# The first feed-forward layer of a two-layer graph kernel, interleaved with the graph layers on either side of it

### What is the reference?

```python
x = x + _L0_gnn_ref(_layernorm(x), adj, weight, bias, node_w, edge_w)   # one head, N = 2048
x = x + _L0_ffn_ref(_layernorm(x), gate_w, thr_w, fc1_w, lora_A, lora_B, fc2_w)
x = x + _L1_gnn_ref(_layernorm(x), adj, Wks, Wqs, Wvs, Wo)              # 8 heads of 64
x = x + _L1_ffn_ref(_layernorm(x), expert_weights, expert_biases, mixer_w, mixer_b)

def _L0_ffn_ref(x, ...):                       # 4 experts, rank 16
    gates = softmax(x @ gate_w.T); thr = sigmoid(x @ thr_w.T) / 4
    w = relu(gates - thr); w = w / sum(w)      # where the sum is 0, by 1
    hidden = relu(einsum('ni,ehi->neh', x, fc1_w))
    lo = einsum('neh,ehr->ner', hidden, lora_A)
    return einsum('ne,ned->nd', w, einsum('neo,edo->ned', einsum('ner,ero->neo', lo, lora_B), fc2_w))
```

### Which lines change?

The norm of the feed-forward layer is taken apart into groups of two tiles: groups 0 to 3 are normalised, transposed and split within the last rows of the first graph layer, groups 4 to 7 within the first hidden pieces, where one bank of PSUM is kept for them. The gate logits, the product of `lora_B` and `fc2`, the gates' small operations, the split of the next weights and the last two row outputs of the graph layer are spread over hidden pieces in the same way; the norm of the next layer is spread over the last pieces, the values and the first projections. The `keep_clock` products of these two norms are gone. Hidden pieces have three banks and three f32 buffers in place of four, `LOW_LAG` is 3, `XT` of this layer and several buffers lie elsewhere, and 7 tiles of values come ahead of the projections. The first row of maxima waits for two of the four last stores, the third row for the others.

```diff
+            def transpose_group(f, g, bank):
+                it, s = g // 2, g % 2
+                pe.wait_ge(xn_ready[s], 2 * (f * QT + it + 1))
+                for k in range(KD):
+                    for r in range(2):
+                        at = (2 * k + r) * P
+                        last = pe.transpose(PS[bank][:, at:at + P], xn_area(f, it)[s][:, r, k * P:(k + 1) * P], identf[:, :])
+                last.then_inc(xn_transposed[s], 1)
...
                     edge_scores(2 * it + 2 + s, range(NCH))
+                    if it == HT - 3 and s == 1:
+                        for g in range(0, 2):
+                            transpose_group(1, g, 4 + g)
+                    if it == HT - 2 and s == 0:
+                        for g in range(2, 4):
+                            group_split(1, g - 2)
+                            transpose_group(1, g, 2 + g)
                     edge_output(it, s)
-            for s in range(2):
-                edge_output(HT - 1, s)
-            pe.wait_ge(x_ready, 1)
...
-            transpose_nodes(1, narrow_products(2, E * D, E + 1))
...
-            LOW_LAG = 2
+            LOW_LAG = 3
...
+            for g in range(4):
+                group_split(1, g)
+                logits(g)
+            for i in range(2):
+                hidden(i)
+            for s in range(2):
+                edge_output(HT - 1, s)
+
+            for i in range(2, STEPS0):
+                if i == 2:
+                    pe.wait_ge(o_read[0], HT + 1)
+                hidden(i)
+                if i >= LOW_LAG:
+                    adapter(i - LOW_LAG)
+                if 5 <= i < 9:
+                    second_product(i - 5)
+                if 4 <= i < 8:
+                    g = i
+                    if g == 4:
+                        pe.wait_ge(o_read[1], HT + 1)
+                    else:
+                        group_split(1, g - 1)
+                    transpose_group(1, g, 7)
+                if 5 <= i < 9:
+                    if i == 8:
+                        group_split(1, 7)
+                    logits(i - 1)
+                if 15 <= i < 19:
+                    gates_transposed(i - 15)
+                if i in (19, 22, 28):
+                    expert_outputs((19, 22, 28).index(i))
+                if 28 <= i < 32:
+                    g = i - 28
...
+                    transpose_group(2, g, 7)
...
-            pe.wait_ge(x_ready, 2)
-            transpose_nodes(2)
...
+            group_split(2, 0)
+            pe.wait_ge(hid_ready, STEPS0 + 1)
+            values(0)
+            adapter(STEPS0 - 1)
...
+            values(1)
+            expert_outputs(NCH - 1)
+            for t in range(2, V_FIRST):
+                values(t)
+            pe.wait_ge(x_ready, 1)
+            for n in range(4):
+                project(n)
+                if n >= 2:
+                    group_split(2, n + 2)
+                transpose_group(2, n + 4, 4 + n % 2)
...
@@ vector @@
-            layernorm(1)
...
+            for i in range(2, STEPS0):
+                if 5 <= i < 9:
+                    nodes_low(1, i - 1, 7)
+                if i in (17, 19, 27):
+                    gated((17, 19, 27).index(i))
+                if 29 <= i < 32:
+                    nodes_low(2, i - 29, 7)
+                hidden_low(i)
+                if i == 2:
+                    reciprocals(1, 1)
...
+                if i == 9:
+                    gate_shift()
+                if 11 <= i < 15:
+                    gates(i - 11)
+                if i in (16, 18, 22):
+                    low = second_low((16, 18, 22).index(i))
+                if i in (20, 23, 29):
+                    experts_added((20, 23, 29).index(i))
+                if i in (21, 22, 24, 25, 30, 31):
+                    n = (21, 22, 24, 25, 30, 31).index(i)
+                    experts_stats(n // 2, n % 2)
+                if i == 25:
+                    variances(0)
+                if i == 26:
+                    reciprocals(2, 0)
...
             def row_maxima(t):
-                if t == 0:
-                    for stored_pair in qk_stored:
+                if t in (0, 2):
+                    for stored_pair in qk_stored[t:t + 2]:
                         dve.wait_ge(stored_pair, 32 * H // 4 + 1)
```

More of the change, by code:

```diff
@@ L152, in cast @@
             return 7
-        PNh, PNl = ([area(40 + 4.5 * s + 2.25 * part, 9 * P // 2, F16) for s in range(3)] for part in range(2))
+        PNh, PNl = ([area(at + 2.25 * part, 9 * P // 2, F16) for at in (49, 44.5, 40)] for part in range(2))
         PAh, PAl = ([area(at + 4 * part, N // 2, F16).rearrange("p (j q) -> p j q", j=NT) for at in (113.5, 0, 8, 53.5)] for part in range(2))
@@ L257, in gnn_moe_program @@
         LAG = SLOTS
+        PROJECTIONS = [(0, q, c) for c in range(NCH) for q in range(2)]
+        PROJECTIONS += [(pair, q, c) for pair in range(1, H // 2) for q in range(2) for c in range(NCH)]
+        STEPS0 = NCH * E * KD
         V_STEPS = 3
@@ L360, in _ @@
                 h, i = t // NT, t % NT
+                if t == LAG:
+                    for stored_pair in qk_stored:
+                        sp.wait_ge(stored_pair, 32 * H // 4 + 1)
                 if h >= 1 and i in (1, 2, 3):
@@ L389, in _ @@
             for first in (hid_ready, hid_low):
-                pool.sem_inc(first, 4)
+                pool.sem_inc(first, 3)
             nc.gpsimd.memset(identf[:, :], 0.0).then_inc(ident_zero, 1)
@@ L409, in _, with clear_own_block @@
             pool.wait_ge(consts_ready, 1)
-            for t in range(NT):
+            def clear_own_block(t):
                 own_block = MASK[:, t, t * P:(t + 1) * P]
@@ L413, in _ @@
                 nc.gpsimd.tensor_tensor(own_block, own_block, not_eye[:, :], ALU.mult).then_inc(eye_cleared, 1)
-            pool.wait_ge(x_ready, 1)
-            nc.gpsimd.memset(BT, 0.0).then_inc(zeroed, 1)
+            for t in range(NT - 2):
+                clear_own_block(t)
+            for s in range(2):
+                pool.wait_ge(mask_ready[s], HT + 1)
             nc.gpsimd.memset(LA, 0.0).then_inc(zeroed, 1)
             nc.gpsimd.memset(LAS[:, :, 1, 1, :], 0.0).then_inc(zeroed, 1)
+            nc.gpsimd.memset(BT, 0.0).then_inc(zeroed, 1)
+            for t in range(NT - 2, NT):
+                clear_own_block(t)
             def row_parts(t):
@@ L422, in row_parts @@
                 pool.wait_ge(row_exp, t + 1)
+                if t == 1:
+                    for stored_pair in qk_stored[2:]:
+                        pool.wait_ge(stored_pair, 32 * H // 4 + 1)
                 cols = slice(cast(t) * P, turned(t) * P)
@@ L469, in transpose_nodes @@
                     pe.wait_ge(w_high, SPLITS[W_OF[f]])
[L470 to L481, removed]
+                for g in range(2 * QT):
+                    pe.wait_ge(xl_ready[g % 2], f * QT + g // 2 + 1)
+                    transpose_group(f, g, g % 2)
+                    keep_clock(3)
+                    if beside is not None and g >= 2:
+                        beside(g - 2)
                 for s in range(2):
@@ L545, in narrow_products, with second_product, hidden, adapter @@
                 return pair_of_tiles
-            transpose_nodes(1, narrow_products(2, E * D, E + 1))
[L549 to L553, removed]
-            LOW_LAG = 2
[L559 to L567, removed]
+            logits = narrow_products(2, E * D, E + 1)
+            def second_product(n):
+                if n == 0:
+                    pe.wait_ge(small_in, 16 * (2 + 1 + E))
+                for o in range(n * KD, (n + 1) * KD):
+                    last = pe.matmul(PS[3][0:ER, 0:D], BT[:, o, :], FC2[:, o, :], start=(o == 0), stop=(o == E * KD - 1),
+                                     skip_group_check=True)
+                if n == E - 1:
+                    last.then_inc(m_product, 1)
+            LOW_LAG = 3
+            def hidden(i):
+                c, o = i // (E * KD), i % (E * KD)
+                pe.wait_ge(hid_ready, i + 1)
+                split_product(PS[4 + i % 3][:, :], lambda a, k: w[a][:, k, o * P:(o + 1) * P],
+                              lambda bb, k: xt[bb][:, k, c * C:(c + 1) * C]).then_inc(hid_psum, 1)
+            def adapter(i):
+                c, o = i // (E * KD), i % (E * KD)
+                pe.wait_ge(hid_low, i + 4)
+                if i == 0:
                     pe.wait_ge(m_copied, 1)
                     pe.wait_ge(zeroed, 3)
-                elif o == 0 and c == 1:
-                    pe.wait_ge(gt_ready, NCH)
-                elif o == 0:
+                elif o == 0 and c >= 2:
                     pe.wait_ge(low_ready, c)
@@ L585, in expert_outputs @@
                         n = 2 * s + r
-                        last = pe.matmul(PS[2 + s][:, r * D:(r + 1) * D], LOWT[:, n * P:(n + 1) * P], MM, start=True, stop=True)
+                        last = pe.matmul(PS[2 + s][:, r * D:(r + 1) * D], LOWT[c % 2][:, n * P:(n + 1) * P], MM, start=True, stop=True)
```

(284 more changed lines are left out.)

279 lines of the change are left out of this document (100 added, 179 removed).

### Where does the old version spend its time?

The page is one execution under the profiler, slowest core; times in us unless marked ns, Lnnn a source line. Parts: engine busy times, 40 slices in busy tenths (PEclk is TensorE's granted clock), DMA queues, the critical chain, the costliest instruction groups (busy, mean ns, idle before and its releaser), DMA issues.

```text
span 1085.9 us, 28553 instructions
## 1 busy us (share of the span) xinstructions
PE 1027.9 (95%) x11238; PEld 670.9 (62%) x11238; DVE 847.4 (78%) x2798; ACT 732.7 (67%) x834; POOL 379.3 (35%) x289
## 2 busy tenths in 40 slices
PE   6989999897989988999999999999999999779998
PEld 3547666673544435777777777777777777765443
DVE  6556566653576558999999999999999999587777
ACT  4565564435555458999999999999999999444000
POOL 1200000000000025666666666666666666200000
PEclk9999999998999999999999999999999999999999
DMA  4098999750001626999999999989999899500000
GB/s 179 9 244 197 209 190 210 117 131 1 1 1 78 227 84 117 163 159 168 164 171 165 161 174 154 183 157 167 170 158 179 158 160 169 140 1 1 24 30 25
DMA packets 389077, 141.11 MB, mean 130 GB/s; under 512 B 373944, under 2 KB 379728, under 8 KB 386640
## 3 DMA queue, kind: packets, MB, share of 16 engines
q1 hardware_dynamic: 388944, 139.29, 67.1%
HBM read 36.48 MB, written 10.49 MB: 43 GB/s over the span
## 4 chain that ended last, share of the span: by engine, by line
PE 56%; DVE 6%; issue 5%; ACT 3%; DMA 0%; POOL 0%; DVEq 0%; POOLq 0%
PE banks L683 14%; PE banks L456 12%; PE banks L668 9%; PE banks L654 9%; PE banks L655 9%; PE banks L724 1%; DVE arena L1313 1%; PE banks L462 1%; ACT arena L914 1%; PE banks L659 1%; DVE RMX L1303 1%; DVE X L1395 1%; DVE arena L1288 1%; PE banks L477 1%; DVE arena L1346 0%
## 5 line engine op out<-in xcount | busy, mean ns | idle before, releaser
L1303 DVE CUSTOM_DVE_ANT_0 arena<-banks,MASK 128x512 f32<-128x512 f32 x512 | 332.0, 687 | 20.5 <-issue 20.5
L430 POOL TENSOR_TENSOR arena<-arena 128x1152 f16<-128x1152 f32 x128 | 305.2, 2384 | 79.8 <-ACT arena L922 79.8
L456 PE MATMUL banks<-arena 128*128 128x512 f16 (+3 forms) x1584 | 311.8, 349 | 10.1 <-DVE arena L1288 5.0
L914 ACT ACTIVATE arena<-arena,RNEG 128x2048 f32<-128x2048 f32 x128 | 256.9, 2007 | 30.1 <-DVE RNEG L1309 30.1
L456 PEld LDWEIGHTS banks<-arena 128*128 128x128 f16 x1584 | 141.5, 98 | 167.9 <-DVE arena L1288 9.5
L683 PEld LDWEIGHTS banks<-arena 128*128 128x128 f16 x6144 | 196.5, 98 | 30.0 <-issue 4.8
L683 PE MATMUL banks<-arena 128*128 128x64 f16 x6144 | 201.4, 194 | 4.0 <-DMA arena<-arena 4.0
L654 PE MATMUL banks<-arena 128*128 128x512 f16 x512 | 194.2, 379 | 0.0
L655 PE MATMUL banks<-arena 128*128 128x512 f16 x512 | 194.0, 379 | 0.0
L1313 DVE TENSOR_TENSOR arena<-banks,arena 128x896 f16<-128x896 f32 x128 | 138.4, 1081 | 5.2 <-ACT arena L931 5.2
L668 PEld LDWEIGHTS banks<-identf,arena 128*128 128x128 f32 x896 | 95.8, 140 | 50.3 <-issue 50.0
(11 more groups left out here) (147 smaller groups left out, 912.2 us busy)
## 6 DMA issues: line engine op xcount, KB each, us to landing
arena<-adj SPq DMA_DIRECT2D x16, 1024.0 KB, 6.9
qk_scratch<-arena SPq DMA_DIRECT2D x16, 512.0 KB, 3.5
arena<-qk_scratch SPq DMA_DIRECT2D x48, 128.0 KB, 3.7
arena<-arena SPq DMA_TRANSPOSE x288, 3.7
arena<-qk_scratch SPq DMA_DIRECT2D x16, 256.0 KB, 4.1
arena<-w_ffn SPq DMA_DIRECT2D x1, 2056.0 KB, 7.8
X<-x SPq DMA_DIRECT2D x2, 1024.0 KB, 7.3
y<-X SPq DMA_DIRECT2D x16, 128.0 KB, 1.7
```

What stands on the lines that cost most here:

```text
L430: nc.gpsimd.tensor_tensor(PNl[t % 3][:, cols], PF[t % 3][:, cols], PNh[t % 3][:, cols], ALU.subtract).then_inc(row_low, 1)
L456: last = pe.matmul(ps, left(a, k), right(b, k), start=(n == 1), stop=(n == 3 * KD), skip_group_check=True)
L914: act.activation(PF[t % 3], PF[t % 3], ACT.Exp, bias=RNEG[:, t % 4:t % 4 + 1], accum_out=RSUMS[:, t % 8:t % 8 + 1]).then_inc(row_exp, 1)
L1303: dve.tensor_tensor_reduce(out=PF[t % 3][:, cols], in0=PS[n][:, :], in1=MASK[:, i, cols], scale=1.0, scalar=-3e38, op0=ALU.add, op1=ALU.ma ...
```

### How fast was the old version?

| | |
|---|---|
| time, median of 3 | 1086.09 us |
| profiled execution: time, span | 1087.69 us, 1085.9 us |
| TensorE busy | 1027.9 us (95%) |
| VectorE busy | 847.4 us (78%) |
| ScalarE busy | 732.7 us (67%) |
| GpSimd busy | 379.3 us (35%) |

### What was predicted before the run?

TensorE was taken to bound the kernel, with both norms wholly on the path: at most 35 us saved, against new waits of 9 to 10 us, gave 1060.5 us, between 1052 and 1070 us.

### Faster or slower?

New time over old: 0.9748, so faster.

The changed kernel takes 1059.72 us (median of 4, 1058.13 to 1060.05), the kernel before 1086.81 us in the same comparison: a ratio of 0.9748, 95% interval 0.9736 to 0.9761, or 27.1 us less. The profiled execution has a span of 1058.2 us against 1085.9 us.

The account below looks back on a forecast made before the run.

Parts of the forecast that it names:

- At most 35 us of waits, filler and lower clock lie at the two boundaries: At the two norms either side of the hidden pieces: 19 us, about 3.5 us of clock and 12 us go, 35 at most.
- first boundary: Norm ahead of the hidden pieces, 213.2 to 253.5 us: 21 us of work stays, some 19 us waits and filler, clock 3.5.
- second boundary: Norm behind the hidden pieces, 317 to 337 us: of 20 us, transposes (5 us) and last products (3 us) stay, 12 go.
- New waits of 9 to 10 us stand against it: Hidden pieces: VectorE and ScalarE overloaded in places, later last-row probabilities, partly covered chain to group 4; 9 to 10 us lost.
- The last rows' probabilities come somewhat later: Last two row outputs of the graph layer, which waited 3.35 us before; part of the 9 to 10 us of new waits.
- The start of attention keeps its length, since its values and exponents are the same: Start of attention: length unchanged, as the nine values beside it and its exponents are the same.
- Strongest way to the other side: without filler the clock falls, 1100 us: Hidden pieces: waits drop the clock, 55 us run at nearly double, up to 49 us lost against 35; slower 0.04.

### Why was the prediction right?

The forecast was 1060.5 us; measured were 1059.72 us, from 1086.81.

The main cause: TensorE sets the time in this stretch, and it now does products at full clock in the places where it waited, ran filler or ran slowly between two layers. From the second-last pair of row outputs to the first score of attention it took 175.4 us before and 147.6 after; 15.1 us of waits became 8.6, 14.7 us of products of no use (filler, there to hold the clock) went, some 5.2 us lost to a lower clock went, and four groups of transposes (1.8 us) moved ahead into the graph layer's loop. Putting the first norm back as one block, with its filler, took the time to 1072.73 us (13.0 us back), putting back the second alone to 1070.98 us (11.3 us back): 24.3 of the 27.1 us, if the two add up, and no run put both back. The other 2.8 us are a remainder that was not run alone. The spreading of the gates and weight splits and the longer lag of the adapter products are candidates for it: with the first norm in one block but these two kept, the wait ahead of the first adapter product was 0.4 us, not 5.5, while the gates brought a wait of 1.8 us into the hidden pieces.

Step by step:

- *At most 35 us of waits, filler and lower clock lie at the two boundaries.* Measured on the trace of before: 15.1 us of waits, 14.7 of filler and 5.2 of lower clock, 35.0 us. That the total agrees so well is partly luck. At the first boundary 19 us were put down as waits and filler, and they are 17.2: three hidden pieces that already ran there (about 4 us, in the 30 records from 243.63 us) were overlooked, and transposes and logits were counted at their full 0.6 and 0.45 us although they follow one another after 0.44 and 0.31. The lower clock was put at 3.5 us and cost some 5.2, since the last row outputs ran at it too: 12.32 us, at full clock 10.65. At the second boundary 12 us were forecast and 12.5 found.
- *New waits of 9 to 10 us stand against it.* They came to 8.6 us, and the reasons given hold: too much work in order on VectorE and ScalarE, the last rows' probabilities, and the chain to group 4. Six of the seven waits end on a VectorE instruction and the seventh on a DMA, but ScalarE stands in most of the chains behind them. Ahead of group 4 (1.51 us at 237.74 us) ScalarE reads:

```profile
233.92 1.28 ACT L855 ACT_TABLE_LOAD   x1
235.21 0.21 ACT L855 ACTIVATE small<-small 128x8 f32<-128x8 f32 x1
```

  That is the root of the second half of the nodes behind a load of its table; the reciprocal steps and the normalising on VectorE follow, and then the transposes. Ahead of the longest wait it is VectorE alone, from start (us) and duration:

```profile
262.06 0.15 DVE GW L1347
...
263.13 0.69 DVE arena L1370
263.82 0.17 DVE GS L1358
...
264.02 0.23 DVE GW L1360
...
264.28 0.69 DVE arena L1364
264.97 0.60 DVE arena L1370
265.57 0.61 DVE arena L1364
266.18 0.04 issue
266.23 0.66 PE banks L627 x4
```

  L1370 is the low part of a hidden piece, L1364 writes the gates out: the gates' small operations stand in VectorE's list between the pieces, and the first group of the gates' transposes waits for both.
- *The last rows' probabilities come somewhat later.* They came 5.3 us after the outputs before them, in place of 3.35 us, but 4 us of logits and hidden products stood in that gap.
- *The start of attention keeps its length, since its values and exponents are the same.* It did (29.1 and 29.3 us), but not for that reason alone. Seven tiles of values had stood between the last projection and the first maxima and hidden the last stores; the change moved them ahead. With the first maxima waiting for all four stores again, VectorE stood 6.1 us, the start of attention took 35.2 us and the kernel 1063.94 us. The relaxed wait is worth 4.2 us by the medians, which the forecast never had in its sum: it does not gain on the kernel before, it keeps the move of the values from costing that much.
- *Strongest way to the other side: without filler the clock falls, 1100 us.* It did not fall: 1.00 in every window from 215.5 to 364 us, although waits of up to 1.76 us stand between the products. The danger was real where nothing else was put in the gaps: the kernel before without the filler of the two norms had clocks of 0.79 and 0.69 there and took 1085.38 us, no faster than the spread shows. So taking the filler out was no gain by itself; products of the neighbouring layers in its place ended waits, filler and lower clock together.

The account reaches the start of attention's steady part with 25.3 us, near the 25.6 us of the forecast; the medians differ by 27.1. What lies behind that point is code that the change does not touch. It took 668.2 us in the profile before, 666.3 in the kernel before without the filler, and 665.7 to 665.8 in the changed kernel and the three kernels with a part of it put back. In the profile before, TensorE waited 2.83 us ahead of attention's last outputs and took 4.51 us for them; without the filler it was 0.67 and 3.04, in the changed kernel 1.36 and 2.96. So the 1.8 us between look like scatter of that part; whether the other executions of the kernel before had it is not shown.

The page Perfetto Trace Analysis of the Trainium skill (Identifying the Most-Contended Engine) says that the busy share of matmuls is not a good measure of how near TensorE is to its best. The trace agrees, with 95% before and 95% after a gain of 2.5%, and for a reason of this kernel: filler and slow products count as busy. The page Perfetto Trace Analysis of the Trainium skill (Optimization Strategy) says that interleaving stretches that are limited by different engines may help. The runs agree: in the second norm VectorE was busy 16.4 of 20 us and TensorE 15.1, half of that with filler, in the hidden pieces TensorE 55 of 55, and taking the interleaving back cost 13.0 us at the first boundary and 11.3 at the second.

### What carries over to other kernels?

Where a tuned kernel has a serial step between two stages, add up on the engine that sets the time three things and not one: its waits, the work of no use that it does there, and what it does at the lower clock; here a busy share of 95% hid 20 of 35 us. Taking out the filler alone gave nothing here while the step itself stayed serial; give the engine products of the neighbouring stage instead. Expect new waits (8.6 us here), and follow each back over all engines: six of seven ended on VectorE, but a root on ScalarE stood in the chain of two of them. When work moves, ask what it had been hiding: seven tiles of values had covered a store, and one wait had to be split in two to keep 4.2 us.

### What did the runs show of the hardware?

Filler keeps the granted clock up in a norm: 1.00 from 317 to 337 us with it, 0.69 from 313 to 333 us in the same norm without it, where eight transposes took about 2 us; at full clock, in the changed kernel at 198.98 us, eight took 1.04. The two effects nearly cancel (1085.38 against 1086.89 us in that comparison). Waits of 1.4 to 1.8 us between full products, four of them within 70 us, left the clock at 1.00, while the outputs behind a wait of 3.62 us took 13.47 us in place of the 10.65 us behind one of 1.35. But the length of the last wait does not settle the clock. These are the first outputs of the graph layer, in code that the runs share, with the second norm put back and with the maxima waiting for all four stores:

```profile
69.59 7.08 PE L543 MATMUL banks<-arena 128*128 128x256 f16 x48 [2.92 <-DMA arena<-arena]
69.55 5.41 PE L543 MATMUL banks<-arena 128*128 128x256 f16 x48 [2.92 <-DMA arena<-arena]
```

The same wait cost 1.7 us of lower clock in one execution and nothing in the other. Likewise six products behind a wait of 1.98 us in the start of attention took 1.47 us in the changed kernel and 2.60 us with the maxima waiting for all four stores, and in the kernel before without the filler six took 1.46 us shortly behind a wait of 3.34 us. A difference of 1.7 us between two profiled executions can be that alone.

ScalarE's two further table loads that the lead of the norm brings (1.28 us each, before and after the root at 175.4 us) did not show in the time of TensorE, which was busy 50 of 50 us from 150 to 200 us. The load at 233.92 us, ahead of the other half's root, is another matter: it stands in the chain that ends the wait of 1.51 us.
